# Linear attention and router ahead of an expert layer on eight cores: five edits to the order and form of small work

**Trace summary.** The page is one execution under the profiler, slowest core; times in us unless marked ns, Lnnn a source line. Parts: engine busy times, 40 slices in busy tenths (PEclk is TensorE's granted clock), DMA queues, the critical chain, the costliest instruction groups (busy, mean ns, idle before and its releaser), DMA issues.

```text
span 120.0 us, 2752 instructions; the slowest of 8 cores (116.6 to 120.0 us)
## 1 busy us (share of the span) xinstructions
PE 114.9 (96%) x1082; PEld 108.0 (90%) x1082; DVE 63.0 (53%) x188; ACT 63.5 (53%) x144; POOL 80.5 (67%) x70
## 2 busy tenths in 40 slices
PE   4999999999999999999999999999999999999990
PEld 4989989989899998988988879999999999999990
DVE  0530468897939579891755745363444214431521
ACT  4100267524756587667924896464368645863310
POOL 5100396999689596564999779993049998886300
PEclk9999988888888888888888885756888888888887
DMA  3998979999950029004989806528029300000001
GB/s 83 254 303 253 323 215 374 398 414 356 330 190 31 0 55 335 15 0 92 332 181 301 270 15 200 194 48 341 9 52 323 109 5 0 0 0 0 0 0 44
DMA packets 4860, 19.33 MB, mean 161 GB/s; under 512 B 1008, under 2 KB 1904, under 8 KB 3056
## 3 DMA queue, kind: packets, MB, share of 16 engines
q1 hardware_dynamic: 4704, 19.16, 49.9%
q10 hardware_dynamic: 144, 0.00, 0.1%
HBM read 19.03 MB, written 0.13 MB: 160 GB/s over the span
## 4 chain that ended last, share of the span: by engine, by line
PE 94%; ACT 2%; DVE 1%; issue 1%; POOL 0%; POOLq 0%; DVEq 0%
PE ps L1103 8%; PE ps L1022 7%; PE ps L1024 7%; PE ps L1023 7%; PE ps L1311 7%; PE ps L1319 7%; PE ps L1312 6%; PE ps L1041 6%; PE ps L1142 4%; PE ps L1068 4%; PE ps L1156 4%; PE ps L1200 4%; PE ps L1111 4%; PE ps L1055 3%; PE ps L1329 3%; PE ps L1207 3%
## 5 line engine op out<-in xcount | busy, mean ns | idle before, releaser
L505 POOL TENSOR_TENSOR fw_l<-fw_raw,fw_h 128x768 fp32r<-128x768 f32 (+2 forms) x30 | 50.1, 1697 | 11.1 <-ACT fw_h L533 10.9
L533 ACT ACTIVATE fw_h<-fw_raw 128x768 fp32r<-128x768 f32 (+2 forms) x30 | 21.9, 789 | 0.0
L997 DVE TENSOR_TENSOR hT_l<-ps,hT_h 128x384 fp32r<-128x384 f32 (+1 forms) x10 | 5.3, 530 | 20.1 <-ACT hT_h L533 20.1
L1311 PE MATMUL ps<-fw_h,x_h 128*128 128x384 f32 (+1 forms) x38 | 15.3, 404 | 0.0
L1312 PE MATMUL ps<-fw_l,x_h 128*128 128x384 f32 (+1 forms) x38 | 14.3, 378 | 0.0
L695 ACT ACTIVATE sg<-ps,lnt 128x384 f32<-128x384 f32 (+1 forms) x10 | 5.6, 555 | 12.4 <-PE ps L1319 12.4
L1319 PE MATMUL ps<-fw_h,x_l 128*128 128x384 f32 (+1 forms) x38 | 11.2, 381 | 0.0
L475 POOL TENSOR_TENSOR ct_h<-ct,zero 128x516 fp32r<-128x516 f32 x4 | 4.2, 1048 | 10.3 <-DMA ct<-in_ctxT 10.3
L592 ACT ACTIVATE ps<-ps,mx 128x257 f32<-128x257 f32 x16 | 7.1, 445 | 5.6 <-DVE mx L810 5.6
L1103 PE MATMUL ps<-ct_h,qu_h 128*128 128x258 f32 x32 | 9.8, 324 | 0.0
L1041 PE MATMUL ps<-ident 128*64 128x64 f32 x88 | 7.7, 269 | 1.6 <-POOL ident L460 1.6
(11 more groups left out here) (178 smaller groups left out, 277.6 us busy)
## 6 DMA issues: line engine op xcount, KB each, us to landing
fw_raw<-in_ffn SPq DMA_DIRECT2D x9, 1152.0 KB, 5.9
ct<-in_ctxT SPq DMA_DIRECT2D x4, 258.0 KB, 11.8
wq<-in_wqT SPq DMA_DIRECT2D x1, 1024.0 KB, 7.9
wk<-in_wk SPq DMA_DIRECT2D x1, 1024.0 KB, 10.7
cn<-in_ctx SPq DMA_DIRECT2D x4, 256.0 KB, 12.4
wv<-in_wvT SPq DMA_DIRECT2D x1, 1024.0 KB, 14.3
wo<-in_woT SPq DMA_DIRECT2D x1, 1024.0 KB, 16.0
lw<-in_lwT SPq DMA_DIRECT2D x1, 1024.0 KB, 17.7
```

The lines of the kernel that those rows point to most:

```text
L505: nc.gpsimd.tensor_tensor(fw_l[s][:, w], fw_raw[s][:, w], f32(fw_h[s][:, w]), ALU.subtract).then_inc(fw_low, 1)
L533: return nc.scalar.activation(dst, src, ACT.Identity)
L1311: mm(dst, x3_h[:, kc, :], weights(fw_h, kc), start=kc == 0, stop=False)
```

**Old kernel.**

- time, median of 2 runs: 121.59 us (121.25 to 121.94)
- the profiled execution: its time, and the span of its slowest core: 121.7 us, 120.0 us
- spans of the 8 cores: 116.6 to 120.0 us
- mean granted TensorE clock by core: 0.816 to 0.835
- busy: PE, ACT, DVE, POOL: 114.9, 63.5, 63.0, 80.5 us
- share of PE in the chain that ended last: 94%
- waits of PE that the trace shows after 5 us: 0.3 us (am, VectorE), 0.2 us (u, ScalarE)

**Reference program.**

```python
x = x + cross_attention(layernorm(x), ctx)            # 16 heads, 257 keys
# linear attention on h = layernorm(x), 16 heads of 16, causal
q, k, v = phi(h @ Wq.T), phi(h @ Wk.T), h @ Wv.T      # phi(z) = softplus(z) + 1e-6
num = sum_{s<=t} (q_t . k_s) v_s ;  den = sum_{s<=t} (q_t . k_s) + 1e-6
x = x + (num / den) @ Wo.T
# experts on h = layernorm(x)
scores = softmax(h @ gate_w.T); w, i = top_k(scores, 2); w = w / w.sum() * 2.5
x = x + sum_e w_e * swiglu_e(h) + shared_swiglu(h)
```

**Modification.**

- The Square of the second half of the rows reads PSUM directly, and TensorE makes the variance between the two halves of the first projection. The features use the negative root with the absolute value (by ScalarE for the queries, VectorE for the keys) in place of the root with the negated magnitude; the positive root is made afterwards for the values.
- The identity products that put `xT` under the output go from behind the first half of the numerators to behind both.
- The output product runs over the contraction halves outside and the output halves inside.
- The linear attention's part of the row mean is made by VectorE (an elementwise product of `o` with the means of the output weights, which TensorE spreads over the rows by two identity products); the part of the cross attention stays on TensorE and goes between the feature transposes.
- The logits are one fp32 product per half in place of three fp32r ones, and no longer scaled by the root before the maximum is taken off; the Exp applies it.
- Fillers: `rows` 3 and `copy` 1 go, `features` 2 to 1, `divide` 3 to 1. Some of ScalarE's splits move.

```diff
-WARM = {"start": 20, "weights": 24, "rows": 3, "features": 2, "scores": 1, "divide": 3, "copy": 1}
+WARM = {"start": 20, "weights": 24, "features": 1, "scores": 1, "divide": 1}
...
 # GpSimd
-            split(gate_h[:], gate_l[:], gate[:], gate_ready, 0)
...
 # ScalarE
-            act.wait_ge(xT_ready["vector"], 2)
-            nc.scalar.activation(sq[:, 1, :], xT[:, 1, :], ACT.Square).then_inc(squared, 1)
+            act.wait_ge(o_made, 2)
+            nc.scalar.activation(sq[:, 1, :], ps[:, O_BANK[1], 0:P], ACT.Square).then_inc(squared, 1)
             guess(1)
+            act.wait_ge(lin_made, 1)
+            nc.scalar.activation(fa[:, 0], ps[:, LIN_BANK[0], 0:D], ACT.Abs).then_inc(fa_abs["scalar"], 1)
...
             for i in range(PIECES):
                 high(3, i)
-            for i in range(2):
-                high(4, i)
             act.wait_ge(oT_made, 1)
             copy(oT[:, 0, :], ps[:, OT_BANK[0], 0:P]).then_inc(oT_ready["scalar"], 1)
-            high(4, 2)
-            high(5, 0)
+            high(4, 0)
...
+            high(4, 1)
             guess(2)
             act.wait_ge(log_shift, 1)
-            nc.scalar.activation(route_ps(1), rl[:], ACT.Exp, accum_out=rsm[:, 1:2]).then_inc(log_exp, 1)
+            act.wait_ge(ln_root, 3)
+            nc.scalar.activation(route_ps(1), rl[:], ACT.Exp, scale=lnt[:, 2, 3:4], accum_out=rsm[:, 1:2]
+                                 ).then_inc(log_exp, 1)
...
             silu(0)
             silu(1)
+            high(4, 2)
+            high(5, 0)
...
 # VectorE
             dve.wait_ge(o_made, 2)
+            dve.wait_ge(squared, 2)
             V.tensor_copy(xT[:, 1, :], ps[:, O_BANK[1], 0:P]).then_inc(xT_ready["vector"], 1)
...
-            negative(0)
-            inverse_root(1)
-            negative(1)
-            relu(0)
+            inverse_root(1, -1)
+            dve.wait_ge(fa_abs["scalar"], 1)
+            negative_part(0)
+            dve.wait_ge(lin_made, 2)
+            V.tensor_scalar(fa[:, 1].bitcast(I32), made(1).bitcast(I32), SIGN_OFF, None, ALU.bitwise_and
+                            ).then_inc(fa_abs["vector"], 1)
             feature_rows(0)
-            relu(1)
+            dve.wait_ge(fa_abs["vector"], 1)
+            negative_part(1)
+            V.tensor_scalar(lnt[:, 1, 1:2], lnt[:, 1, 3:4], -1.0, None, ALU.mult).then_inc(root_positive, 1)
             feature_rows(1)
...
-            tags()
+            st.add(V.tensor_copy(route_ps(1, E + TAGS)[:, E:], taken[:, TOP:]))
+            dve.wait_ge(means_made, 1)
+            st.link(V.scalar_tensor_tensor(y[:], lo_mean_rows(), 1.0, o[:], ALU.mult, ALU.mult, accum_out=mean_o[:]))
+            V.scalar_tensor_tensor(mean[:], ps[:, MEAN_BANK, MEAN_AT:MEAN_AT + 1], x_bo_sum[:, 1:2], mean_o[:],
+                                   ALU.subtract, ALU.add).then_inc(mean_ready, 1)
...
 # TensorE
-            for kc, who in enumerate(("scalar", "vector")):
-                pe.wait_ge(xT_ready[who], 2)
-                ins = project_rows(LIN_BANK[0], 0, kc)
-            ins.then_inc(lin_made, 1)
+            pe.wait_ge(xT_ready["scalar"], 2)
+            project_rows(LIN_BANK[0], 0, 0)
             variance(1)
+            pe.wait_ge(xT_ready["vector"], 2)
+            project_rows(LIN_BANK[0], 0, 1).then_inc(lin_made, 1)
...
-            keep_warm(WARM["rows"], 1)
+            pe.wait_ge(lo_centered, KC)
+            for kc in range(KC):
+                mm(lo_mean_rows(kc * P, P), lo_mean[:, kc:kc + 1].broadcast_to([P, P]), ident[:], start=True, stop=True)
             transpose_features(0)
+            pe.wait_ge(by_mean_ready, 1)
+            mm(ps[:, MEAN_BANK, MEAN_AT:MEAN_AT + 1], by_mean[:], per_row[:], start=True, stop=True
+               ).then_inc(means_made, 1)
             keep_warm(WARM["features"], 2)
...
-                if et == 0:
-
-                    for kc in range(KC):
-                        mm(ps[:, X3_BANK[kc], 0:P], ident[:], xT[:, kc, :], start=True, stop=False)
-            keep_warm(WARM["divide"], 4)
+            for kc in range(KC):
+                mm(ps[:, X3_BANK[kc], 0:P], ident[:], xT[:, kc, :], start=True, stop=False)
+            keep_warm(WARM["divide"], 5)
             transpose_rows(OT_BANK, o, o_ready, oT_made)
-            keep_warm(WARM["copy"], 0)
-            pe.wait_ge(lo_centered, KC)
-            for et in range(KC):
-                for kc, who in enumerate(("scalar", "vector")):
-                    if et == 0:
-                        pe.wait_ge(oT_ready[who], 1)
+            for kc, who in enumerate(("scalar", "vector")):
+                pe.wait_ge(oT_ready[who], 1)
+                for et in range(KC):
                     ins = mm(ps[:, X3_BANK[et], 0:P], lw[:, 3, kc, et * P:(et + 1) * P], oT[:, kc, :],
                              start=False, stop=kc == KC - 1)
-                ins.then_inc(y_made, 1)
-            pe.wait_ge(by_mean_ready, 1)
-            row_mean = ps[:, MEAN_BANK, MEAN_AT:MEAN_AT + 1]
-            mm(row_mean, by_mean[:], per_row[:], start=True, stop=False)
-            for kc in range(KC):
-                ins = mm(row_mean, oT[:, kc, :], lo_mean[:, kc:kc + 1], start=False, stop=kc == KC - 1)
-            ins.then_inc(mean_made, 1)
+                    if kc == KC - 1:
+                        ins.then_inc(y_made, 1)
...
-                    ins = mm3(ps[:, LOG_BANK, 0:E], (x3_h[:, kc, :], x3_l[:, kc, :]),
-                              (gate_h[:, kc, :], gate_l[:, kc, :]), kc == 0, kc == KC - 1)
+                    pe.wait_ge(x3_kept, kc + 1)
+                    ins = mm(route_ps(0), x3T[:, kc, :], gate[:, kc, :], start=kc == 0, stop=kc == KC - 1)
...
                 if first:
-                    pe.wait_ge(x3_kept, KC + 1)
+                    logits()
+                    pe.wait_ge(mean_ready, 1)
                     variance(2)
                     pe.wait_ge(x3_low, KC)
-                    logits()
```

More of the change, by code:

```diff
@@ L67 @@
 EPS = 1e-6
-SIGN_ON = -0x80000000
+SIGN_OFF = 0x7FFFFFFF
 ROUTE_SCALE = 2.5
@@ L154, in build @@
         gate = sb("gate", [P, KC, E])
-        gate_h = sb("gate_h", [P, KC, E], F32R)
-        gate_l = sb("gate_l", [P, KC, E], F32R)
         lw = sb("lw", [P, 4, KC, D])
@@ L165, in build @@
         mean = sb("mean", [P, 1])
+        mean_o = sb("mean_o", [P, 1])
         x = sb("x", [P, D])
@@ L265, in build @@
         OT_BANK, MEAN_BANK, MEAN_AT = (4, 6), 5, 256
+        LO_MEAN_BANK, LO_MEAN_AT = 7, 256
         ROWS_BANK, BY_MEAN_BANK = (0, 3), 0
@@ L282, in build @@
         c_last_ready = sem("last_keys_copied")
-        gate_ready = sem("router_weights_split")
         masks = sem("masks_steps")
@@ L298, in build @@
         var_made = sem("variance_made")
-        mean_made = sem("row_means_made")
+        means_made = sem("means_made")
+        mean_ready = sem("row_means_ready")
+        root_positive = sem("positive_root_ready")
         x3_kept = sem("expert_rows_kept")
@@ L327, in build @@
         v_made = sem("values_made")
-        fa_abs = sem("feature_magnitudes_ready")
+        fa_abs = {e: sem(f"feature_magnitudes_by_{e}") for e in ("scalar", "vector")}
         fa_exp = sem("feature_exponentials_ready")
@@ L357, in route_ps, with lo_mean_rows @@
             return ps[:, LOG_BANK, 16 * i:16 * i + n]
+        def lo_mean_rows(at=0, n=D):
+            return ps[:, LO_MEAN_BANK, LO_MEAN_AT + at:LO_MEAN_AT + at + n]
         def bank3(i, n):
@@ L644, in _ @@
             nc.scalar.activation(sq[:, 0, :], ps[:, O_BANK[0], 0:P], ACT.Square).then_inc(squared, 1)
-            act.wait_ge(xT_ready["vector"], 2)
-            nc.scalar.activation(sq[:, 1, :], xT[:, 1, :], ACT.Square).then_inc(squared, 1)
+            act.wait_ge(o_made, 2)
+            nc.scalar.activation(sq[:, 1, :], ps[:, O_BANK[1], 0:P], ACT.Square).then_inc(squared, 1)
             guess(1)
+            act.wait_ge(lin_made, 1)
+            nc.scalar.activation(fa[:, 0], ps[:, LIN_BANK[0], 0:D], ACT.Abs).then_inc(fa_abs["scalar"], 1)
             act.wait_ge(ln_root, 2)
-            for j in range(2):
-                act.wait_ge(fa_abs, j + 1)
+            for j, who in enumerate(("scalar", "vector")):
+                act.wait_ge(fa_abs[who], 1)
                 nc.scalar.activation(fe[:, j], fa[:, j], ACT.Exp, scale=lnt[:, 1, 3:4]).then_inc(fa_exp, 1)
@@ L667, in _ @@
             act.wait_ge(masks, PADS)
+            act.wait_ge(root_positive, 1)
             nc.scalar.activation(vaug[:, :, 0:LD], ps[:, V_BANK, 0:D].rearrange("p (h e) -> p h e", e=LD),
-                                 ACT.Identity, scale=lnt[:, 1, 3:4]).then_inc(v_ready, 1)
+                                 ACT.Identity, scale=lnt[:, 1, 1:2]).then_inc(v_ready, 1)
             for i in range(PIECES):
                 high(3, i)
-            for i in range(2):
-                high(4, i)
             act.wait_ge(oT_made, 1)
             copy(oT[:, 0, :], ps[:, OT_BANK[0], 0:P]).then_inc(oT_ready["scalar"], 1)
-            high(4, 2)
```

(62 more changed lines are left out.)

**After the run.** Faster: a run takes 3.1% less time than it did.

The kernel takes 117.86 us (median of 11 runs, 117.45 to 120.25) against 121.69 us (10 runs); the ratio is 0.9686 with a 95% interval of 0.9669 to 0.9704. That is 3.1% or 3.8 us faster.

What follows compares the result with a forecast made beforehand. TensorE, busy 96% of the span, was taken to set the time. Variance, identity products, row mean and logits summed to about 2.5 us, giving 119.1 us; with the clock undecided it predicted 119.0 us, range 117.2 to 120.9.

Steps and rivals of the forecast that it cites:

- In my likeliest case it stays.: Linear attention, about 79 us: second stretch at clock 0.50 remains, costing some 1.4 us; if it goes, 117.7 us.
- The reason named, fewer one-column and eight-column products: Clock fell to 0.50 at 79 us behind such products; with fewer, the second stretch may go, for 117.7 us.
- The variance, forecast at 0.8 us: Linear attention's start: squaring from PSUM and a variance not behind the first projection bring the root about 0.8 us forward.
- The features follow: After the earlier root, the feature work comes forward too, since the cut fillers leave TensorE room.
- The identity products, forecast at 0.8 us: Placed behind the numerators' second half, they replace most of the 1.59 us filler; transposes come about 0.8 us forward.
- Row mean and logits, forecast at 0.5 to 0.7 and 0.3 us: VectorE's row mean takes 0.5 to 0.7 us of one-column products off TensorE; fp32 logits, two products for six, 0.3 more.
- The sum: Linear attention up to the first expert chunk: all order gains less the losses, about 2.5 us, giving 119.1 us.
- the 0.2 us of idle time: Set against the gains: some 0.2 us of idle time stays, besides the output product finishing both halves late.
- The feared loss through fewer fillers: TensorE idles among 32-row products, clock falls twice more (2.8 us), late root holds first gate: 124 us; slower, chance 0.05.

**Why the prediction was right in its time and direction, and where its steps missed.**

The forecast was 119.0 us, from 2.5 us of shorter order, with the low clock as it was; measured were 117.86 us from 121.69.

**The main cause.** The gain of 3.8 us is shorter order first, and one stretch of low clock less after it. The order: on a core that stays at the 0.81 clock, the time from the cross attention's output product to the second group of expert products fell from 20.03 to 18.08 us, 1.95 us, and all that follows kept its 39.3 us. The clock: before, 21 of 80 cores at that clock had the mean of two stretches at 0.50 (119.9 us against 116.9 us without any), and where all or most cores stood at that clock the slowest was one of these; after, none of 100 did, and where no core had a long stretch the slowest ended at about 116.1 us. The second stretch is worth 1.3 to 1.4 us by the time between two marks on single cores. Some 0.5 us is left; as far as the two profiles show, it comes from the starts: the cores with two stretches before began the output product at 57.9 to 58.0 us, those with one after at 57.1 and 57.4 us. 0.50 is the 1.2 GHz level of TensorE's clock, 0.81 belongs to the 2.4 GHz level under a cap. The Trainium skill ("TensorE: Matmul & The Clock Gate", section "Seeing it yourself") states such a cap of 13/16 for a whole die when three or more of its cores run dense matmuls; the 0.81 of the loaded cores agrees. Other executions here do not follow it: with all eight cores running the kernel, no core of one chip stayed at the cap, and on another two cores of a die had a mean of 0.83 beside two at 0.98 and 1.0. There the measurement decides.

**The step that failed: "In my likeliest case it stays."** This was said of the second low stretch. It went, and its price was right: 1.4 us forecast, 1.3 to 1.4 measured. The forecast for this case was 117.7 us, close to the 117.86 measured, but in part by luck: with the 1.95 us of order that were measured the same sum gives 118.2 us. The reason named, fewer one-column and eight-column products, is borne out one way: with only the row mean and the logits changed in the kernel before, 0 of 18 cores at the cap had two stretches, and moving the identity products alone left them on 10 of 24. Every late fall that a profile shows lies within some 0.9 us behind the start of the last eight-column product. The other way is weaker: with these two parts taken back out of the changed kernel 7 of 30 cores had the mean clock of two stretches. What stays open there: the mean does not tell two stretches from one of double length, and no profile of the kernel with both put back shows the late stretch itself. Taking back one part alone did nothing that can be told from chance (0 of 30 for the logits, 1 of 32 for the row mean, 2 of 44 for the variance).

**The variance, forecast at 0.8 us, is worth 0.39 us.** With that part alone put back the kernel took 118.8 us, and the path grew by 0.39 us. The root does come earlier, by 0.63 us at the first feature exponential. But the second exponential, for the keys, comes only 0.45 us earlier, since VectorE's absolute value of the keys before it waits 0.20 us for TensorE's projection of the keys, and that came only 0.15 us earlier than in the kernel before. "The features follow" held for the queries and in part for the keys, and the scores need both: they came 0.38 us earlier.

**The identity products, forecast at 0.8 us, are worth 0.85 us** with their fillers: right. They kept the second half of the numerators waiting, and VectorE's division behind it; now they fill the time of that division. Put back between the numerators, the kernel took 119.0 us. Moved alone in the kernel before they gave 0.68 us.

**Row mean and logits, forecast at 0.5 to 0.7 and 0.3 us, are worth 0.36 and 0.27 us.** The logits are as forecast, since the next products follow at once. The row mean is not: its three one-column products stood mostly in a wait for the high parts of x3, which ScalarE made behind two weight splits (1.57 us). With the row mean and logits alone changed in the kernel before, the step from the output product to the first expert product became 0.24 us shorter and ended in 0.30 us of waiting; and the row mean's other product, now between the feature transposes, made the scores 0.26 us later, so nothing was left of it. In the full change one of the splits and one filler between the transposes go too; there the step is 0.32 us shorter than with the row mean put back, and the scores keep their place within 0.05 us.

**The sum** was 2.5 us against 1.95 measured. The forecast's terms add up to 2.5 us before the 0.2 us of idle time that it names against them, so 2.3 would have been its own sum. The two misses, too much order and too little clock, cancelled in part: 119.0 us forecast, 117.9 measured.

**The feared loss through fewer fillers came, but seldom.** The forecast put it at eight fillers shrinking to three (counted in the diff they are ten), with a clock that falls twice more, for 2.8 us; its 124 us for this case is 123.2 by its own terms. In most executions there was no loss, and the share of cores with no low stretch rose from 15 of 80 to 67 of 100. But on 5 of 100 cores the fall behind the 32-row products lasted 10 us, which cost 2.4 us more than the usual one, and the four executions with such a core took 120.1 to 120.3 us. All kernels built on the changed one together have 12 such long stretches on 260 cores at the cap, the kernel before and those built on it none on 122. Which part of the change lets them in is open: with three fillers in place of one behind the numerators there was still one on 24 cores, and the other fillers were not put back.

**What to carry to other kernels.**

Take the time between two marks on one core at one clock, before any median: here it split the 1.95 us of order into parts that added up to within 0.08 us, and gave each stretch at the low clock its price. Where the metric is the slowest of several cores, ask what that core meets and the others don't; a term that only the worst core pays, such as a second stretch at the low clock, can weigh nearly as much as all the reordering. And follow an earlier input to the last consumer in its chain: of 0.63 us at the first exponential, 0.38 us reached TensorE's scores.

**What the runs showed of the hardware that was not expected.**

- TensorE's records are 94% to 100% busy in the three microseconds before each late fall to 0.50 in the profile of the kernel before, and it still falls. It fell behind the one-column and eight-column products, and with three and six of them taken out (two fp32 ones in place of the six) no core of 18 had two stretches.
- A fall does not always last the same time: in one execution of the changed kernel, behind the same 32-row products, it lasted some 3.5 us on two cores and 10 us on two others.
- Cores of one program on one chip differ in whether they fall: in one execution of the kernel before one core had no low stretch, four one and three two, with the same instructions.
- Chips differ more than kernels. On one chip the mean clocks were 0.90 to 1.0, and the kernel before took 112.36 us instead of 121.7 us; on another, in one execution, some cores stood at 0.82 to 0.83 and others at 1.0.
- The logits' two fp32 products took 0.44 us from their start to the start of what follows, the six fp32r ones 0.80 us, for 8 columns each.
